# A fourth place for left products, in the banks of x and of the tall sums, in a pairwise-interaction tower

**Profile.** One profiled execution on the slowest core, in us unless ns is written; L12 is line 12 of the kernel. 1 busy time (PEld: TensorE's weight loads), 2 busy tenths in 40 slices (PEclk: granted clock), 3 DMA queues, 4 the chain that ended last, 5 costly groups with the idle time before them and its releaser, 6 DMA issues.

```text
span 188.6 us, 3052 instructions; the slowest of 8 cores (179.8 to 188.6 us)
## 1 busy us (share of the span) xinstructions
PE 108.7 (58%) x856; PEld 68.8 (36%) x856; DVE 71.3 (38%) x88; ACT 78.7 (42%) x528; POOL 113.0 (60%) x140
## 2 busy tenths in 40 slices
PE   0001111231111111123739999999999999999995
PEld 0000000010000000010525655555676778886682
DVE  0000000000000000000237879898989798978011
ACT  0012110111111111110039598989899989854111
POOL 3777877777778777720209295868686867722000
PEclk9999999999999999999985899999999999999999
DMA  4999999811111111100000000000000000000000
GB/s 97 291 304 315 339 332 304 273 24 28 28 28 28 28 30 27 26 17 0 0 0 3 0 0 7 0 0 2 3 0 3 2 7 0 3 2 0 3 0 0
DMA packets 5506, 12.04 MB, mean 64 GB/s; under 512 B 2161, under 2 KB 2162, under 8 KB 5362
## 3 DMA queue, kind: packets, MB, share of 16 engines
q1 hardware_dynamic: 3442, 9.76, 16.3%
q0 software_dynamic: 2048, 2.10, 5.0%
HBM read 11.85 MB, written 0.00 MB: 63 GB/s over the span
## 4 chain that ended last, share of the span: by engine, by line
PE 46%; POOL 32%; issue 10%; another core or an unknown queue 7%; DMA 2%; ACT 1%; ACTq 0%; POOLq 0%
POOL rows L288 32%; PE left L466 16%; PE left L453 14%; PE sum_ps L480 8%; PE left L499 4%; PE left L446 2%; PE left L544 2%; DMA ids_sb<-ids 1%; DMA rows<-tbl,ids_sb 1%; ACT lent L329 1%; PE left L548 0%; PE x_ps L494 0%; ACT h2T L354 0%; PE left L550 0%
## 5 line engine op out<-in xcount | busy, mean ns | idle before, releaser
L386 DVE TENSOR_TENSOR flat<-left,rows 128x1024 f32<-128x1024 f32 x30 | 36.5, 1217 | 102.5 <-remote 96.4
L288 POOL DMA_INDIRECT rows<-tbl,ids_sb x64 | 60.6, 946 | 19.0 <-issue 17.0
L321 ACT ACTIVATE flat<-flat 128x64 f32<-128x64 f32 x240 | 57.5, 243 | 6.6 <-DVE flat L386 6.6
L428 PE MATMUL x_ps<-ident,rows 128*128 128x128 f32 x32 | 14.3, 446 | 69.6 <-DMA rows<-tbl,ids_sb 53.5
L321 ACT ACTIVATION_READ_ACCUMULATOR flat<-flat 128x1 f32 x240 | 45.2, 188 | 0.0
L466 PE MATMUL left<-x,w 64*128 64x256 f32 x256 | 36.9, 410 | 4.2 <-DVE flat L386 4.2
L297 POOL TENSOR_TENSOR flat<-flat 128x256 f32<-128x256 f32 x30 | 21.9, 729 | 26.9 <-DVE flat L386 26.9
L453 PE MATMUL left<-w,x 64*128 64x512 f32 (+2 forms) x192 | 33.3, 459 | 3.8 <-ACT lent L329 3.1
L314 ACT ACTIVATE x<-x_ps 128x128 f32<-128x128 f32 x32 | 8.9, 278 | 60.9 <-PE x_ps L428 38.1
L428 PEld LDWEIGHTS x_ps<-ident,rows 128*128 128x128 f32 x32 | 5.8, 182 | 77.7 <-issue 77.7
L466 PEld LDWEIGHTS left<-x,w 64*128 64x128 f32 x256 | 25.6, 201 | 19.0 <-issue 17.1
(11 more groups left out here) (28 smaller groups left out, 23.0 us busy)
## 6 DMA issues: line engine op xcount, KB each, us to landing
w<-w_cross SPq DMA_DIRECT2D x15, 512.0 KB, 5.9
rows<-tbl,ids_sb POOLq DMA_INDIRECT x64
w_sb<-w SPq DMA_DIRECT2D x1, 1024.0 KB
w_sb<-w SPq DMA_DIRECT2D x1, 512.0 KB
w_own_sb<-w_own SPq DMA_DIRECT2D x1, 256.0 KB
ids_sb<-ids SPq DMA_DIRECT2D x1, 32.0 KB, 2.3
z<-dense SPq DMA_DIRECT2D x1, 16.0 KB
w_sb<-w SPq DMA_DIRECT2D x1, 1.0 KB
```

The source lines that it names most:

```text
L288: pool.indirect_dma_start(rows[:, t, f, :], None, tables[f], bass.IndirectOffsetOnAxis(ap=ids[:, t, f:f + 1], axis=0),).then_inc(rows_load ...
L321: last = nc.scalar.activation(pair, pair, ACT.Copy, accum_out=z[:, t, c, at + r:at + r + 1])
L386: nc.vector.tensor_tensor(out, factors, right, ALU.mult).then_inc(prod_ready, 1)
L428: nc.tensor.transpose(x_ps[:, i % K1, :], pair, ident[:, :]).then_inc(x_in_psum, 1)
```

**Starting point.**

- median time of 3 runs: 188.94 us (188.23 to 189.11)
- time of the profiled execution: 190.19 us
- its span, slowest core (core 1): 188.6 us, mean granted TensorE clock 0.982
- spans of cores 0 to 7: 183.2, 188.6, 183.0, 186.4, 183.1, 179.9, 182.4, 179.8 us
- mean granted clock of cores 0 to 7: 1.000, 0.982, 1.000, 0.991, 1.000, 1.000, 1.000, 0.999
- busy on core 1: PE 108.7 us, DVE 71.3 us, ACT 78.7 us, POOL 113.0 us

**Reference program.**

```python
e = stack([tbl_f[ids[:, f]] for f in range(32)], axis=1)      # 2048 x 32 x 64
i, j = triu_indices(32, k=1)                                  # 496 pairs
left = einsum('bpd,pde->bpe', e[:, i, :], W)                  # W: 496 x 64 x 64
z = sum(left * e[:, j, :], axis=-1)                           # 2048 x 496
h = concatenate([z, dense_ctx], axis=1)                       # 2048 x 512
h = maximum(h @ W_top1 + b_top1, 0)                           # 512 -> 512
h = maximum(h @ W_top2 + b_top2, 0)                           # 512 -> 256
y = h @ W_top3                                                # 256 -> 1
```

**Change tried.** Step 3 writes its left products into the two banks of `x` and of the tall sums. The three places then go on with step 4 in the first of them. So steps 4, 5 and 6 wait for steps 0, 1 and 2 (before: 1, 2 and 3), step 3 waits for none, and from step 7 on a step waits for step k-3 as before. The places that the tower's first and last layers use at the end are renamed with the steps that they follow. The tiles `x_ps` and `sum_ps` become views of one tile, `side`.

```diff
 NLEFT = 3
+SPARE_STEP = NLEFT
...
-H1_SLOT = (NSTEP - 4) % NLEFT
+H1_SLOT = (NSTEP - 5) % NLEFT
...
 def slot(k):
-    return k % NLEFT if k < NSTEP - 1 else (NSTEP - 3) % NLEFT
+    k = k if k < NSTEP - 1 else NSTEP - 3
+    return k % NLEFT if k < SPARE_STEP else (k - 1) % NLEFT
 
 
 def slot_user(k):
 
-    return k - NLEFT if k < NSTEP - 1 else NSTEP - 3
+    if k == NSTEP - 1:
+        return NSTEP - 3
+    return k - NLEFT - 1 if k <= SPARE_STEP + NLEFT else k - NLEFT
...
         left = ps("left", [P, NLEFT, 2, BANK])
-        x_ps = ps("x_ps", [P, K1, P])
-        sum_ps = ps("sum_ps", [P, TB, P])
+        side = ps("side", [P, 2, BANK])
+        x_ps = side[:, 0, :].rearrange("p (q n) -> p q n", n=P)
+        sum_ps = side[:, 1, 0:TB * P].rearrange("p (t n) -> p t n", n=P)
...
+        def left_at(k):
+            return side[:, :, :] if k == SPARE_STEP else left[:, slot(k), :, :]
...
             for k in range(NSTEP):
                 if k < CAREFUL and k:
                     pe.wait_ge(prod_ready, dve_before(k))
-                elif k >= NLEFT:
+                elif k > SPARE_STEP:
                     if slot_user(k) in LENT:
                         pe.wait_ge(lent_copied, lent_before(slot_user(k)) + 1)
                     else:
```

More of the change, by code:

```diff
@@ L328, in copy_left @@
                     act.wait_ge(lent_ready, n - NLENTS + 1)
-                nc.scalar.activation(lent[:, n % NLENTS, :].rearrange("p (h c) -> p h c", h=2), left[:, slot(k), :, :],
+                nc.scalar.activation(lent[:, n % NLENTS, :].rearrange("p (h c) -> p h c", h=2), left_at(k),
                                      ACT.Copy).then_inc(lent_copied, 1)
@@ L370, in multiply_flat @@
                     right = right.unsqueeze(1).broadcast_to([P, 2, BANK])
-                    factors, out = left[:, slot(k), :, :], flat_products(k).rearrange("p (h c) -> p h c", h=2)
+                    factors, out = left_at(k), flat_products(k).rearrange("p (h c) -> p h c", h=2)
                 elif s[0] == "square":
@@ L374, in multiply_flat @@
                     right = right.unsqueeze(1).broadcast_to([P, 4, BANK // 2])
-                    factors = left[:, slot(k), :, :].rearrange("p h (m c) -> p (h m) c", m=2)
+                    factors = left_at(k).rearrange("p h (m c) -> p (h m) c", m=2)
                     out = flat_products(k).rearrange("p (h c) -> p h c", h=4)
@@ L379, in multiply_flat @@
                     right = right.unsqueeze(1).broadcast_to([P, 2, 4, 2 * D])
-                    factors = left[:, slot(k), :, :].rearrange("p h (m c) -> p h m c", m=4)
+                    factors = left_at(k).rearrange("p h (m c) -> p h m c", m=4)
                     out = flat_products(k).rearrange("p (h m c) -> p h m c", h=2, m=4)
@@ L383, in multiply_flat @@
                     right = fields.rearrange("p (j f) d -> p j (f d)", f=4)[:, :, D:3 * D].rearrange("p j (h d) -> p h j d", h=2)
-                    factors = left[:, slot(k), :, :].rearrange("p h (j d) -> p h j d", d=D)
+                    factors = left_at(k).rearrange("p h (j d) -> p h j d", d=D)
                     out = flat_products(k).rearrange("p (h j d) -> p h j d", h=2, d=D)
@@ L391, in multiply_tall @@
                     dve.wait_ge(tall_summed, (n - NTALLS) // TURN + 1)
-                nc.vector.tensor_tensor(tall_products(n), left[:, slot(k), :, :], tall_right(n), ALU.mult).then_inc(prod_ready, 1)
+                nc.vector.tensor_tensor(tall_products(n), left_at(k), tall_right(n), ALU.mult).then_inc(prod_ready, 1)
             def end_sums(k):
@@ L440, in left_flat @@
                 s = FLAT_CELLS[c]
-                at = left[:, slot(k), :, :]
+                at = left_at(k)
                 if s[0] == "own":
@@ L465, in left_tall @@
                     for h in range(2):
-                        last = nc.tensor.matmul(left[:, slot(k), h, u * ROWS:(u + 1) * ROWS], w[halves(h), i, col:col + P],
+                        last = nc.tensor.matmul(left_at(k)[:, h, u * ROWS:(u + 1) * ROWS], w[halves(h), i, col:col + P],
                                                 x[halves(h), m, :, :].rearrange("p t n -> p (t n)"), start=True, stop=True)
```

**Forecast.** It took TensorE to bound the main loop, with gains only at the start of the pairwise part: 1.9 us, plus 1.7 us with a chance of about a third, so 188.9 less 2.3 gives 186.6 us, range 184.7 to 189.0.

**Outcome.** The edit saved 0.77% of the run time.

The changed kernel took 187.26 us (median of 6 runs, 187.15 to 187.67) against 188.82 us for the kernel before (6 runs, 188.21 to 189.41). The ratio is 0.9923, 95% interval 0.9898 to 0.9948: 0.8% faster. The forecast was 186.6 us.

What follows compares the result with a forecast made beforehand.

Steps and rivals of the forecast that it cites:

- Which wait moves, and where: Start of the pairwise part: step 4 needs only step 0's product, step 5 the copy; core 0 and its like win nothing.
- 1.9 us surely: Core 1: step 5 starts about 98.6 us instead of 100.52, and the TensorE-bound loop carries 1.9 us to the end.
- 1.7 us more with a chance of about a third: Behind the gap: if the clock stays up, steps 5 to 7 take about 1 us each instead of about 1.8.
- The sum: Whole kernel: 1.9 us, and 1.7 us with a chance of about a third; 188.9 less 2.3 gives 186.6 us.
- The way to the other side: TensorE's own results arrive late, gap shifts behind step 4, more cores run half-speed: 190 us; chance of slower 0.08.

Runs made afterwards that it cites:

- filler in the gap: Kernel before, plus step 4's two matmuls repeated uselessly between steps 3 and 4, into the banks of x and the tall sums: 188.32 us, ratio 0.9947.

**Why the forecast came close, and which step of it failed.**

The change lets step 4 of the pair products start without the copy of step 1, because step 3 was put into two PSUM banks that are free at that time. It made the kernel 0.8% faster (187.26 against 188.82 us, ratio 0.9923, 0.9898 to 0.9948).

**The main cause is TensorE's clock, not the work done earlier.** On cores 1 and 3, which end last, TensorE's first results reach the other engines some 3 us late, and TensorE idles. In the kernel before the granted clock fell to the 1.2 GHz level around this gap in 40 of 46 spans of these cores (two per execution), and such spans averaged 186.8 us (shorter fall) or 187.8 us (longer fall) against 185.5 us for the 6 without. In the changed kernel the clock stayed up in 10 of 12 spans, and these average 185.5 us as well. In the eight profiled spans the clock's part can be told from that of the delay: without a fall the end came 88.5 us behind the start of ScalarE's copy of step 1 on all five such cores, in three different kernels; with a fall it came 89.6 to 91.1 us behind it. With the new places but the old waits the kernel was back at the old time (ratio 0.9999, 0.9971 to 1.0027); the kernel before with nothing changed but one useless pair of matmuls in the gap was 0.5% faster (0.9947, 0.9916 to 0.9977).

- *Which wait moves, and where: step 4 leaves the wait for the copy of step 1 to step 5, and only the cores with a gap gain.* Right: step 4 follows step 3 at once, step 5 waits for the copy (97.99 us on core 1), and cores 0 and 2 and the other die, which have no gap at step 4, gained nothing (core 0 had 182.8 us in the mean of 23 executions before and of 6 after).
- *"1.9 us surely", by step 5 starting that much earlier, carried to the end by a loop that TensorE bounds.* This step failed. Where the clock stays up, the early start of step 4 is worth nothing that can be seen: two executions with the copy at 96.82 and at 96.84 us, one with step 4 at 95.51 (changed kernel) and one at 98.01 us (new places, old waits), reach the first tall sums within 0.1 us of each other (102.82 and 102.91 us), and both have spans of 185.3 us. Later in the loop TensorE is the bound (busy for 20.00 of the 20 us from 110 to 130 us on core 1 of both kernels), but the few steps behind the delay are not: VectorE starts its products only at the late release, at 96.9 us, starts one every 1.1 us or so, and was busy for 8.00 of the 8 us from 97 to 105 us on the core with step 4 at 98.01 us. The 1.9 us (100.52 less 98.6) also held step 4 at its half-clock length, 2.08 us, which belongs to the other term: at full clock it takes 1.13 us (filler in the gap).
- *"1.7 us more with a chance of about a third", if the clock is kept up.* The mechanism was right and its weight far too small: it is all of the gain that can be seen. A fall cost 1.3 us (186.8 less 185.5) or 2.3 us (187.8 less 185.5) in the means, and the change removed most falls. Three steps at 1 us instead of 1.8 us would also be 2.4 us and not the 1 to 2 us that were given.
- *The sum.* 1.9 us and a third of 1.7 us are 2.5 us, not the 2.3 us that were taken off. One term too large and one too small cancelled in part: 2.3 us forecast, 1.6 us measured. That the forecast came within 0.7 us of the time is luck as much as judgement.
- *The way to the other side, results of TensorE arriving late and more cores at half speed.* Its condition held: with step 1 given to VectorE, this engine too got it only at 97.26 us, 7.4 us after its start, and the time stayed (ratio 1.0011, 0.9978 to 1.0044). Its consequence did not: with the gap behind step 4 the clock fell in 2 of 12 spans, not more often than the 40 of 46 before.

How the change keeps the clock up is shown only in part. It and the useless matmuls have in common that TensorE does one more group of matmuls ahead of the gap, and both kept the clock more often (10 of 12 and 13 of 20 spans, against 6 of 46). The gap also became shorter on some cores, and the five profiled falls followed idle times of 2.72 to 4.44 us, four of the five kept clocks idle times of 1.14 to 2.17 us. But core 3 of the changed kernel kept its clock over 3.16 us of idle time, with TensorE busy for 1.08 of the 4 us from 94 to 98 us, hardly more than the 1.01 us of the same core before. So neither the length of the gap nor the busy time around it decides alone.

The Trainium skill, page "TensorE: Matmul & The Clock Gate", Part 1, says that "the default state is throttled, and activity releases the throttle"; the trace agrees, with step 1 at 2.08 us in its first dense stretch and such groups at 1.03 us later. The same page of the Trainium skill says that the moment of the rise differs from run to run of one kernel. The trace of the kernel before has it at different steps on its two late cores: the matmuls of step 3 took 1.14 us on core 1, mostly at full clock, and 1.95 us on core 3, at the lower level. That this also decides whether the clock falls afterwards is not shown.

Open: why cores 1 and 3 of the eight get TensorE's first results late, in the kernel before, the changed one and all three others. It shows from step 0 on (core 1 before: matmuls from 84.59 us, VectorE's product at 89.44 us; core 5: from 84.38 us, product at 86.57 us), and the profile of core 1 before shows no DMA traffic between 83 and 96 us. A smaller delay shows on cores 0 and 2 of the same die: on core 0 before ScalarE's copy starts at 93.94 us, 1.4 us behind the end of step 1, on core 4 of the other die 0.1 us behind it (92.54 us). Open too is why a fall in the changed kernel seemed to cost only 0.4 us (185.95 less 185.53, two spans): its profiled execution had none. With the useless matmuls the kernel before reached the changed kernel's time only in the 4 of 10 executions in which both cores kept the clock (187.11 to 187.26 us); whether a fuller filler would do it in all was not tried.

**What to carry to other kernels.**

When TensorE idles for a few us at the start of a dense stretch, look at the granted clock behind the gap before counting the gap itself: here the gap's own work was worth nothing and the half-speed stretch 1.3 to 2.3 us. A wait removed from one engine is a gain only if the other engine fed by it isn't the one that sets the pace right behind it, so follow both chains to the first step where they meet again. Where single executions differ by such an event, sort the cores' spans by their clock first and compare within a class.

**What was not expected of the hardware.**

Two matmuls whose results nobody reads, issued in the gap, shortened the whole kernel by 0.5% (ratio 0.9947), because the half-speed stretches of 0.982 mean clock vanished and 13 of 20 spans kept full clock instead of 6 of 46. On two of the eight cores, the same two in every profiled execution, TensorE's first results are taken late: on core 1 before, ScalarE started at 97.51 us, 4.5 us behind the end of the matmuls of step 1, and VectorE at 97.58 us, 2.9 us behind the end of those of step 2, within 0.07 us of each other. And moving a step's products to other PSUM banks, shared with tiles that are idle at that time, had no cost (ratio 0.9999, 0.9971 to 1.0027).
